# The delta layer of a fused two-layer network: gram from channels by head, and the triangular inverse as a series of squared factors

### What does this kernel compute?

```python
def _L1_attn_ref(x, Wq, Wk, Wv, Wo, Wb, Wa, Wg, conv_q, conv_k, conv_v, o_norm_w, A_log, dt_bias):
    q, k, v = (silu(causal_depthwise_conv(x @ W.T, conv)) for W, conv in ...)   # conv over 4 steps
    q, k = l2norm(q), l2norm(k)                                                 # per head of 32
    beta = sigmoid(x @ Wb.T)
    g = -exp(A_log) * softplus(x @ Wa.T + dt_bias)
    def step(S, (q_t, k_t, v_t, g_t, b_t)):                                     # 32 steps
        S = S * exp(g_t)
        u = b_t * (v_t - k_t @ S)
        S = S + outer(k_t, u)
        return S, (q_t * dk ** -0.5) @ S
    o = o * rsqrt(mean(o * o) + EPS) * o_norm_w * silu(x @ Wg.T)
    return o @ Wo.T
```

### Which lines change?

The channels of queries, keys and values are laid out on the host so that the first 96 rows of a chunk are three heads of queries or keys, and the last 32 are a head of values. The gram is then taken straight from the convolution's output; the sums of squares come from a matmul with a table of heads, and the norms and beta enter as a factor on the gram. A is split into blocks of 4 on the diagonal (`inner`) and the rest (`outer`). The inner part is inverted by its finite series, the rest by three factors I + M, I + M^2, I + M^4, each applied to the values by the same matmuls that square M (64 columns: M beside the values). GpSimd makes three decay tables in place of two, the first two from a transposed decay; the block masks are no longer made there. Outside lane c: the bias row of layer one enters as a matmul, two normalising operations per tile go, one ternary comparison moves from GpSimd to VectorE, the activation of the convolution is done in three parts, the first matmuls on ones are 20 instead of 10, and `ORDER` is new.

The diff, cut to its core (`ORDER`, the lists of signals, the memory layout and most removed lines of lane c are left out):

```diff
...
-WARM = 10
+WARM = 20
 LOG_TERMS = 7
-LEVELS = [2, 4, 8, 16]
+INNER = 4
...
+    put("inner", (p % S > s) & (p % S // INNER == s // INNER))
+    put("outer", -1.0 * (p % S // INNER > s // INNER))
...
-                pool.tensor_scalar(quant[0], ternary_of[2], scales[:, 8:9], None, ALU.is_lt).then_inc(s["below"], 1)
...
                 yield "e.dts"
-                pool.wait_ge(*at(t, "dexp"))
-                pool.tensor_tensor(my.DTI, my.DEX, const("incl").unsqueeze(1).to_broadcast([P, SH, S]),
-                                   MUL)
-                pool.tensor_tensor(my.DTS, my.DEX, const("strict").unsqueeze(1).to_broadcast([P, SH, S]),
-                                   MUL).then_inc(sem(t, "dts"), 1)
+                def table(out, decay, mask, ready, done):
+                    pool.wait_ge(*at(t, ready))
+                    pool.tensor_tensor(out, decay, const(mask).unsqueeze(1).to_broadcast([P, SH, S]), MUL).then_inc(sem(t, done), 1)
+                table(my.INNER, my.DEXN, "inner", "dexn", "inner_tab")
+                table(my.OUTER, my.DEXN, "outer", "dexn", "outer_tab")
+                table(my.INCL, my.DEX, "incl", "dexp", "incl_tab")
...
-                yield "c.mask"
-                pool.wait_ge(*at(t, "tri", 1))
-                pool.wait_ge(*at(t, "cv_u", 1))
-                offs = const("offs").rearrange("p (m j) -> p m j", m=len(LEVELS))
-                for a, b in ((0, 1), (1, len(LEVELS))):
-                    pool.tensor_tensor(my.AL[:, a:b], my.ATP.unsqueeze(1).to_broadcast([P, b - a, SH, S]),
-                                       offs[:, a:b].unsqueeze(2).to_broadcast([P, b - a, SH, S]),
-                                       MUL).then_inc(sem(t, "levels"), 1)
...
+                mm(my.PA[:, 0, 0:D], ones4[0:1, :], biasrep[0:1, :], start=True, stop=False)
...
+                def gram(g):
+                    for r in range(3):
+                        rows = slice(r * SD, (r + 1) * SD)
+                        for b in range(BT):
+                            ts = slice(b * S, (b + 1) * S)
+                            mm(my.PC[b * S:(b + 1) * S, r, 2 * g * S:(2 * g + 2) * S],
+                               my.CTH[rows, 2 * g + 1, ts], my.CTH[rows, 2 * g:2 * g + 2, ts],
+                               start=True, stop=True, tile_position=(r * SD, b * S))
+                def sums(f):
+                    at_col = 4 * S + (0, 6, 3, 9)[f]
+                    return mm(my.PC[:, 0, at_col:at_col + 3], my.SQ[:, f], const("head"), start=True, stop=True)
+                yield "c.gram0"
                 pe.wait_ge(*at(t, "cv_u"))
+                pe.wait_ge(*at(t, "dexp"))
+                gram(0)
+                pe.wait_ge(*at(t, "sq"))
                 for f in range(3):
...
+                    sums(f)
+                yield "c.gram1"
+                pe.wait_ge(*at(t, "cv_u", 1))
+                gram(1)
+                pe.wait_ge(*at(t, "sq", 1))
+                sums(3).then_inc(sem(t, "ss_ps"), 1)
                 yield "c.values"
...
+                pe.wait_ge(*at(t, "cv_u", 2))
+                for f in range(4):
+                    tr(my.PD[:, f * SD:(f + 1) * SD], my.CTH[3 * SD:P, f, :], ident[3 * SD:P, 3 * SD:P])
+                tr(my.PD[:, 4 * SD:SV], my.CTH[0:2 * SD, 4, :], ident[0:2 * SD, 0:2 * SD]).then_inc(sem(t, "val_ps"), 1)
+                def product(out, stationary, moving, heads=range(SH)):
+                    for h in heads:
                         for b in range(BT):
                             rows = slice(b * S, (b + 1) * S)
...
+                            last = mm(out(rows, h), stationary[rows, h], moving[rows, h],
                                       start=True, stop=True, tile_position=(b * S, b * S))
...
+                    last.then_inc(sem(t, "r_ps"), 1)
+                half = lambda a: range(3 * a, 3 * a + 3)
+                single = lambda bank: lambda rows, h: bank[rows, h * S:(h + 1) * S]
+                joint = lambda rows, h: my.PC[rows, h // 3, h % 3 * 2 * S:(h % 3 + 1) * 2 * S]
+                yield "c.r1"
+                pe.wait_ge(*at(t, "innert"))
+                pe.wait_ge(*at(t, "values"))
+                product(single(my.PD), my.A4, my.A4T)
+                yield "c.r2"
+                pe.wait_ge(*at(t, "qq"))
+                product(single(my.PD), my.A4, my.QX)
+                for a in range(2):
+                    yield f"c.r3{'_1' * a}"
+                    pe.wait_ge(*at(t, "t4", a))
+                    product(joint, my.T4, my.LB, half(a))
+                for a in range(2):
+                    yield f"c.r4{'_1' * a}"
+                    pe.wait_ge(*at(t, "mt", a))
+                    product(joint, my.MTX, my.NB, half(a))
+                for a in range(2):
+                    yield f"c.r5{'_1' * a}"
+                    pe.wait_ge(*at(t, "m2t", a))
+                    product(joint, my.M2T, my.MB, half(a))
+                for a in range(2):
+                    yield f"c.r6{'_1' * a}"
+                    pe.wait_ge(*at(t, "m4t", a))
+                    product(single((my.PC[:, 2], my.PD)[a]), my.M4T, my.V2, half(a))
+                yield "c.r7"
+                pe.wait_ge(*at(t, "v3", 1))
+                product(single(my.PC[:, 1]), my.PMT, my.V3)
...
-                for part, taps in enumerate((("conv",), ("vconv3", "vconv4"))):
+                for part, (tap, cs) in enumerate((("conv", slice(0, 3)), ("vconv3", slice(3, 4)), ("vconv4", slice(4, 5)))):
                     yield f"e.silu{part}"
-                    for tap in taps:
-                        act.wait_ge(*at(t, tap, 3 * CK - 4 if tap == "conv" else CK - 2))
-                    cs = slice(3 * part, min(3 * part + 3, QKVC))
+                    act.wait_ge(*at(t, tap, 3 * CK - 4 if tap == "conv" else CK - 2))
...
+                yield "c.gram0"
+                act.wait_ge(*at(t, "cv_u"))
+                act.activation(my.SQ[:, 0:3], my.CTH[:, 0:3], ACT.Square).then_inc(sem(t, "sq"), 1)
+                yield "c.gram1"
+                act.wait_ge(*at(t, "cv_u", 1))
+                act.activation(my.SQ[:, 3], my.CTH[:, 3], ACT.Square).then_inc(sem(t, "sq"), 1)
                 yield "c.values"
                 act.wait_ge(*at(t, "val_ps"))
...
+                act.copy(my.VN.rearrange("p h d -> p (h d)"), my.PD[:, 0:SV]).then_inc(sem(t, "values"), 1)
+                yield "c.r1"
+                act.wait_ge(*at(t, "r_ps"))
+                act.copy(my.QX.rearrange("p h s -> p (h s)"), my.PD[:, 0:SH * S]).then_inc(sem(t, "qq"), 1)
+                for k, (out, done) in enumerate(((my.NB, "nb"), (my.MB, "m2"), (my.RB, "m4"))):
+                    for a in range(2):
+                        yield f"c.r{3 + k}{'_1' * a}"
+                        act.wait_ge(*at(t, "r_ps", 2 + 2 * k + a))
+                        act.copy(out[:, 3 * a:3 * a + 3].rearrange("p h s -> p (h s)"), my.PC[:, a, 0:6 * S]).then_inc(sem(t, done), 1)
+                yield "c.r7"
+                act.wait_ge(*at(t, "r_ps", 10))
...
+                    then(dve.tensor_scalar(quant[1], ternary_of[k], scales[:, 6 + k:7 + k], None, ALU.is_lt))
...
-                yield "d.scale"
-                norm_scale(t, "d", 0, my.xin)
-                dve.wait_ge(*at(t, "ln_x_d"))
-                dve.wait_ge(s["bias"], 1)
-                dve.tensor_tensor(my.ytmp, my.XN[:], biasrep, ADD).then_inc(sem(t, "ysum"), 1)
             def lane_a(t):
                 my = tiles[t]
@@ -1521,14 +1487,15 @@
                     dve.wait_ge(s["prep_act"], 3)
                 dve.tensor_tensor(my.xbeta, my.xin, beta, ADD).then_inc(sem(t, "xbeta"), 1)
                 dve.wait_ge(*at(t, "residual_ps_a"))
-                dve.wait_ge(*at(t, "ysum"))
-                dve.tensor_tensor(my.ytmp, my.ytmp, my.PA[:, 0, 0:D], ADD).then_inc(sem(t, "summary"), 1)
+                dve.wait_ge(*at(t, "ln_rstd_d"))
+                dve.scalar_tensor_tensor(my.ytmp, my.xin, my.ve["d"][:, 1:2], my.PA[:, 0, 0:D], MUL,
+                                         ADD).then_inc(sem(t, "summary"), 1)
...
+                yield "e.dts"
+                dve.wait_ge(*at(t, "dexp"))
+                dve.transpose(my.DEXN.rearrange("p h s -> p (h s)"),
+                              my.DEX.rearrange("p h s -> p (h s)")).then_inc(sem(t, "dexn"), 1)
...
+                flat = lambda v: v.rearrange("p h s -> p (h s)")
+                grams = my.PC[:, :, 0:4 * S].rearrange("p r (g x) -> p g r x", g=2)
+                by_head = lambda v: v.rearrange("p (g r) x -> p g r x", g=2)
+                yield "c.ss"
+                dve.wait_ge(*at(t, "ss_ps"))
+                dve.wait_ge(*at(t, "gates", 5))
+                dve.scalar_tensor_tensor(cs[:, 12:18], my.PC[:, 0, 4 * S + 6:4 * S + 12], 4e-6, gates[:, 18:24],
+                                         ADD, MUL).then_inc(sem(t, "sden"), 1)
```

(175 more changed lines are left out.)

188 lines of the change are left out of this document (59 added, 129 removed).

### Where does the old version spend its time?

How to read it: one execution, slowest core, us unless ns; L and a number is a source line. 1 busy time by engine, 2 the same in 40 slices (tenths; PEclk the granted TensorE clock), 3 DMA queues, 4 the chain that set the end, 5 groups by cost and what they waited for, 6 DMA issues and landing times.

```text
span 224.6 us, 5245 instructions; the slowest of 8 cores (217.8 to 224.6 us)
## 1 busy us (share of the span) xinstructions
PE 201.5 (90%) x2106; PEld 156.3 (70%) x2106; DVE 140.3 (62%) x504; ACT 94.9 (42%) x264; POOL 48.0 (21%) x82
## 2 busy tenths in 40 slices
PE   7697887889999999999999987797596988999995
PEld 7446656655888877576666774576565577899984
DVE  0608787949645555797997568953968334666320
ACT  2020374567871433777895273344152121243220
POOL 1001615890261006050000000243145002000000
PEclk9999998899999999999999999958557557999999
DMA  2999999940598000000000000000000000000000
GB/s 57 307 315 339 296 308 278 244 109 3 173 306 296 0 3 0 1 0 0 3 0 1 1 3 0 0 3 3 3 4 6 3 3 3 0 3 0 0 23 23
DMA packets 11849, 17.53 MB, mean 78 GB/s; under 512 B 2257, under 2 KB 9297, under 8 KB 11826
## 3 DMA queue, kind: packets, MB, share of 16 engines
q1 hardware_dynamic: 11826, 17.21, 25.6%
HBM read 16.94 MB, written 0.26 MB: 77 GB/s over the span
## 4 chain that ended last, share of the span: by engine, by line
PE 70%; DVE 16%; ACT 5%; issue 4%; DMA 3%; POOL 1%; SPq 0%; POOLq 0%
PE psx L655 23%; PE psx L1045 6%; PE psx L912 5%; PE psx L1129 4%; PE psx L918 4%; PE psx L928 4%; PE psx L966 3%; PE psx L896 3%; DMA WS<-in_W_inout 3%; PE psx L852 3%; DVE W L1456 2%; DVE LT L1499 2%; ACT LT L1199 2%; PE psx L906 2%; PE psx L669 1%
## 5 line engine op out<-in xcount | busy, mean ns | idle before, releaser
L655 PE MATMUL psx<-WM,XNT 128*128 128x176 f32 x128 | 23.0, 331 | 0.6 <-DVE LT L1909 0.6
L1045 PE MATMUL psx<-LT 32*32 32x32 f32 x960 | 16.4, 227 | 6.6 <-DVE LT L1840 2.7
L655 PEld LDWEIGHTS psx<-WM,XNT 128*128 128x128 f32 x128 | 20.2, 199 | 2.0 <-DVE LT L1909 1.4
L1045 PEld LDWEIGHTS psx<-LT 32*32 32x32 f32 x960 | 13.7, 138 | 11.0 <-ACT LT L1361 3.1
L1280 ACT ACTIVATE CT<-CT,stat_b 128x257 f32<-128x257 f32 x32 | 16.1, 503 | 6.7 <-DVE stat_b L1628 6.4
L912 PE MATMUL psx<-LT 128*128 128x257 f32 x64 | 16.8, 387 | 0.0
L1628 DVE CUSTOM_DVE_ANT_0 CT<-CT,psx 128x257 f32<-128x257 f32 x32 | 12.8, 420 | 3.9 <-PE psx L912 3.6
L655 PEld LDWEIGHTS psx<-XNT,W 128*128 128x128 f32 x112 | 13.4, 192 | 1.3 <-issue 1.2
L655 PE MATMUL psx<-XNT,W 128*128 128x128 f32 x112 | 14.2, 277 | 0.0
L1389 ACT ACTIVATE LT<-psx 128x176 f32<-128x176 f32 x16 | 5.1, 318 | 19.2 <-PE psx L655 19.0
L912 PEld LDWEIGHTS psx<-LT 128*128 128x128 f32 x64 | 11.0, 190 | 2.5 <-issue 1.2
(11 more groups left out here) (270 smaller groups left out, 432.1 us busy)
## 6 DMA issues: line engine op xcount, KB each, us to landing
CT<-in_ctxT SPq DMA_DIRECT2D x4, 514.0 KB, 11.5
WM<-in_W_o SPq DMA_DIRECT2D x1, 2048.0 KB, 18.3
up<-in_W_up SPq DMA_DIRECT2D x1, 1792.0 KB, 12.9
WM<-in_W1T SPq DMA_DIRECT2D x1, 1408.0 KB, 8.4
WM<-in_W2T SPq DMA_DIRECT2D x1, 1408.0 KB, 12.2
WM<-in_W3T SPq DMA_DIRECT2D x1, 1408.0 KB, 16.1
W<-in_W_attn SPq DMA_DIRECT2D x1, 1024.0 KB, 12.7
WS<-in_W_delta SPq DMA_DIRECT2D x1, 844.0 KB, 10.4
```

The source lines that it names most:

```text
L655: last = mm(o, lhs(c), rhs(c), start=c == 0, stop=c == n - 1)
L1045: last = mm(o[rows, h * S:(h + 1) * S], stationary[rows, h], moving[rows, h], start=True, stop=True, tile_position=(b * S, b * S))
```

### How long did it take before?

| | |
|---|---|
| time, median of 3 runs | 223.91 us (223.62 to 225.98) |
| profiled execution, time / span of its slowest core | 226.44 us / 224.6 us |
| spans of the 8 cores | 217.8 to 224.6 us, granted clock 0.906 to 0.923 |
| busy: TensorE / its weight loads | 201.5 us (90%) / 156.3 us (70%) |
| busy: VectorE, ScalarE, GpSimd | 140.3 us (62%), 94.9 us (42%), 48.0 us (21%) |
| chain that ended last | TensorE 70%, VectorE 16%, ScalarE 5%, issue 4%, DMA 3%, GpSimd 1% |

### Faster or slower?

Change in run time: -4.0%.

| | before | after |
|---|---|---|
| time, median | 224.22 us (4 runs, 223.62 to 225.98) | 215.53 us (4 runs, 214.37 to 216.79) |
| ratio, 95% interval | | 0.960 (0.952 to 0.968) |
| profiled execution, time / span | 226.44 / 224.6 us | 214.37 / 212.2 us |
| TensorE busy, median of the 8 cores | 196.2 us | 189.8 us |
| VectorE busy, median of the 8 cores | 140.5 us | 137.7 us |

What follows compares the result with a forecast made beforehand. The prediction took TensorE's matmul time to bound the delta layer mostly. From 223.9 us, less 7.5 of work and 2 of idle time, plus 2 for VectorE, it reached 216.4, taken as 216.8 us, range 211.5 to 222.0.

Steps and rivals of the forecast that it cites:

- That matmul time bounds the delta layer: Delta layer, about 143 to 190 us: TensorE is mostly busy, so matmul time taken out there mostly shortens the kernel.
- The rival: Delta layer: its gain is the shorter chain of turns between engines; from a follow-up, not the prediction; no chance given.
- The products: Delta rule on TensorE: seven products per tile in place of ten, 12.0 us where they cost 16.4, 4.4 less.
- The term "TensorE loses about 7.5 us of work": Delta layer: products 4.4 us less, query and key transposes (4.2 us) gone, sums of squares about 1 us added.
- the sums of squares, put at 1 us: Delta layer on TensorE: new small matmuls for the sums of squares, about 1 us by estimate.
- The 2 us of idle time: TensorE before the products: of 6.6 us idle, 2 us expected to go through fewer turns and overlapping halves.
- The 2 us charged for VectorE: Delta layer: with more small operations VectorE works about 1 us more per tile, 2 us in all added.
- That the edits at the start cancel: Kernel start: dropped normalisation operations and the third ternary comparison, moved to VectorE, about cancel.
- 7.5 us net: Delta layer: 7.5 us of TensorE work and 2 us of idle time off, 2 us for VectorE added.

### Why the prediction came out right, and which terms were off

The forecast was 216.8 us, and 215.53 was measured; the ratio to the kernel before is 0.960 (0.952 to 0.968). The main cause of the gain is TensorE work taken out of the delta layer. Put alone into the kernel before, the new delta layer took 217.66 us where that kernel took 224.74, 7.1 us less. In the median core TensorE's busy time fell by 5.7 us (196.2 to 190.5), of which the groups of the rule (products, gram, transposes, sums of squares) make 4.65 (22.15 to 17.5 us). When three products per tile that nobody waits for were put back into the kernel after, 4.0 to 4.4 us of matmuls, it took 220.45 us, 4.9 more. The edits at the start are the second, smaller cause. Alone, they took 3.4 us off the kernel before.

- **That matmul time bounds the delta layer** was right. The rival was that the shorter chain of turns between the engines does it. With six copies per tile made twice, 3.8 us of delay without a matmul, the kernel took 216.14 us, 0.4 to 0.6 more than without (1.5 to 1.75 more by the profiles of the stage): the turns are cheap beside the work.
- **The products** were priced at 12.0 us after, from the time of the old ones and of the 32x64 gram. They took 12.1, where the old ones took 16.4. That pair is of the slowest cores; in the median core it is 12.15 where the old ones took 15.6, a saving of 3.45 us and not 4.4.
- **The term "TensorE loses about 7.5 us of work"** was too large: the rule lost 4.65 us with the new delta layer alone and 3.1 in the kernel after (22.15 to 19.05 us, median core). Most of the miss is the sums of squares, put at 1 us without a row behind it. They took 3.2 us (2.6 with the new delta layer alone): 16 matmul records of 308 ns each for only three moving columns, with their weight loads at 256 ns, where a transpose with 128 moving columns took 373. A matmul whose stationary side has 128 columns is not cheap for having few moving ones. The Trainium skill (TensorE: Matmul & The Clock Gate, "LDWEIGHTS (loading the stationary operand)") says that a load takes its time by the columns and not by the rows; the trace agrees: loads of 32 rows and 128 columns took 184 ns, those of 128 rows and 32 columns 109. The rest of the miss is the transposes of the values, 1.7 us for 1.1, and the gram, 2.0 for 1.4, which were not charged, and the products of the median core.
- **The 2 us of idle time** came in large part. Before the products TensorE's idle time fell from 7.3 to 4.95 us in the median core; new waits before the sums of squares and the values' transposes took some of it back, so that all waits of the rule fell by 1.6 us (8.65 to 7.05), and by 1.35 with the new delta layer alone.
- **The 2 us charged for VectorE** do not show. Summed over the groups of the projection, the rule and the experts, its work did rise by 2.1 us (55.1 to 57.2, median core, new delta layer alone), about as forecast. But TensorE's waits in the rule fell all the same, and the gain was 7.1 us.
- **That the edits at the start cancel** was wrong. Alone, with the new order of the start, they took 221.37 us against 224.74, 3.4 us less; on top of the new delta layer and in the old order they brought 2.2. In the kernel after, neither the new order nor the ten more first matmuls was worth anything that could be told from the noise (215.46 and 215.71 us without them). What is left is the other edits: two normalising operations less per tile on VectorE, the bias as a matmul, the third comparison taken from GpSimd, the last chunk of a down-projection multiplied in full. VectorE's busy time fell by 2.7 us with them, and TensorE's waits for it in the first 60 us from 1.8 to 3.7 us on a core to 0.5 to 0.8. Which of them counts most was not tried.

Groups that the change does not touch show what the clock gave, and it went both ways. The 40 records of the projection into queries, keys and values took 5.2 us in the median core before, 6.45 with the new delta layer alone and 5.7 in the kernel after. The experts' first matmuls (128 records with 176 moving columns) took 23.45, 21.8 and 22.6 us. How much the clock gave in all is not known. Of the 7.1 us of the delta layer, 4.65 are work of the rule and 1.35 its waits; about 1 us is not assigned, and what the new order in this part brought was not tried.

So luck had a part. Within the delta layer the work was credited with some 3 us too much, and the 2 us charged to VectorE, which nothing shows to have been paid, and the 1 us not assigned made up for it: 7.5 us net were forecast and 7.1 measured. The start, put at nothing, brought 2.2 us on top, so the kernel came out 1.3 us below the forecast.

### What carries over to other kernels?

Where two tiles are played against each other and TensorE is busy four fifths of the time, count its work before the turns between engines: 4.0 to 4.4 us of added matmuls cost 4.3 to 4.9 us, while 3.8 us of added delay cost 0.4 to 1.75. Price a small matmul by both its sides, stationary and moving, and take the nearest row whose stationary side is as wide. Work that leaves an engine in a stage where another waits for it counts there, even when the engine's total is far from full: the edits at the start were worth 2.2 to 3.4 us with VectorE busy for six tenths of the span. And compare stages by the median core: the slowest core of the execution profiled before spent 7.3 us on a group that took the seven others 5.2, and by that core alone the unchanged projection would seem to have gained 2 us.

### What did the runs show of the hardware?

Two records per matmul in float32 are seen throughout (24 small matmuls, at four positions of the array, one for each sequence, are 48 records). The matmuls with three moving columns took 308 ns at the mean, those with 128 moving columns and the same stationary width 373 ns in the same stage; both groups lie partly at the lower clock, with 252 and 272 ns for the fastest of each and 374 and 474 ns for the slowest. Adding matmuls to the waits did not raise the clock enough to pay for them: the mean granted clock over the cores and runs was 0.942 with them and 0.938 without, and the kernel was 4.9 us slower. A higher clock near the start was not worth time either: with ten first matmuls less the clock between 12 and 16 us was 0.58 in place of 0.87, and the kernel was 0.2 us slower, within the noise.
